# x loaded first, later weights held back, and the opening steps reordered in an attention and FFN layer

### What is the reference?

```python
def layer(x, W_K, W_Q, W_V, W_O, w1, w2, w3):      # x: (4, 1024, 256), 16 heads of 128, FFN 704
    n = layernorm(x)
    k, q, v = (einsum('ihd,bpd->biph', W, n) for W in (W_K, W_Q, W_V))
    scores = einsum('biph,biqh->biqp', k, q)
    masked = scores * tril - 1e10 * (1 - tril)
    attn = softmax(masked / sqrt(128))
    z = einsum('biqp,biph->biqh', attn, v)          # heads side by side: (4, 1024, 2048)
    x = x + einsum('df,bqf->bqd', W_O, z)
    n = layernorm(x)
    quant = lambda w: clip(round(w / (mean(abs(w)) + 1e-8)), -1, 1)
    hidden = sigmoid(n @ quant(w1).T) * (n @ quant(w2).T)
    return x + hidden @ quant(w3).T
```

### What does the change do?

The order of the loads is x (all four pieces), W_V, W_QK of head 0, mask, W_QK of head 1. Then the queue's engine waits until W_QK of head 0 has landed, and only then issues W_O, the residual rows and the FFN weights. TensorE transposes the third piece of x before the first V product instead of behind it. ACT writes the high parts of W_V and W_QK behind the first two pieces of x instead of before them. POOL makes all four reciprocal roots before the low part of W_V, instead of two before and two behind. VectorE writes the low part of the first V product behind those of the third and fourth pieces of x.

```diff
--- before.py
+++ after.py
@@ -67,7 +67,7 @@
 
 
 PE_BEFORE = [
-    ("L", 0, 0), ("L", 1, 0), ("V", 0, 0), ("L", 2, 0), ("L", 3, 0), ("QK", 0, 0), ("V", 0, 1), ("QK", 0, 1), ("QK", 0, 2),
+    ("L", 0, 0), ("L", 1, 0), ("L", 2, 0), ("V", 0, 0), ("L", 3, 0), ("QK", 0, 0), ("V", 0, 1), ("QK", 0, 1), ("QK", 0, 2),
     ("S", 0, 0), ("V", 0, 2), ("S", 0, 1), ("S", 0, 2), ("V", 0, 3), ("S", 0, 3), ("QK", 1, 0), ("QK", 1, 1), ("QK", 1, 2),
 ]
 PE_HEAD = [
@@ -86,7 +86,7 @@
     ("DN", 1, 4), ("DN", 1, 5),
 ]
 ACT_BEFORE = [
-    ("L", 0, 0), ("L", 1, 0), ("V", 0, 0), ("L", 2, 0), ("L", 3, 0), ("QK", 0, 0), ("V", 0, 1), ("QK", 0, 1), ("QK", 0, 2),
+    ("L", 0, 0), ("L", 1, 0), ("WV", 0, 0), ("WQK", 0, 0), ("L", 2, 0), ("V", 0, 0), ("L", 3, 0), ("QK", 0, 0), ("V", 0, 1), ("QK", 0, 1), ("QK", 0, 2),
     ("S", 0, 0), ("V", 0, 2), ("S", 0, 1), ("S", 0, 2), ("V", 0, 3), ("QK", 1, 0), ("S", 0, 3), ("QK", 1, 1), ("QK", 1, 2),
 ]
 ACT_HEAD = [
@@ -103,7 +103,7 @@
 ]
 DVE_BEFORE = [
     ("N", 0, 0), ("N", 1, 0), ("NA", 0, 0), ("N", 2, 0), ("NA", 1, 0), ("L", 0, 0), ("N", 3, 0), ("NA", 2, 0), ("L", 1, 0),
-    ("NA", 3, 0), ("V", 0, 0), ("L", 2, 0), ("L", 3, 0), ("V", 0, 1), ("QK", 0, 0), ("QK", 0, 1), ("S", 0, 0), ("QK", 0, 2),
+    ("NA", 3, 0), ("L", 2, 0), ("L", 3, 0), ("V", 0, 0), ("V", 0, 1), ("QK", 0, 0), ("QK", 0, 1), ("S", 0, 0), ("QK", 0, 2),
     ("V", 0, 2), ("S", 0, 1), ("S", 0, 2), ("S", 0, 3), ("QK", 1, 0), ("QK", 1, 1), ("R", 0, 0), ("V", 0, 3), ("S", 1, 0),
     ("QK", 1, 2),
 ]
@@ -377,14 +377,14 @@
                 else:
                     sp.dma_start(raw_qkv[:, raw[part]], wqkv[g][:, raw[part]]).then_inc(w_in[part], 16)
 
-            load_x(0)
-            load_x(1)
-            load_w("v", 0)
-            load_w("qk_0", 0)
-            load_x(2)
-            load_x(3)
+            for n in range(XN):
+                load_x(n)
+            for part in ("v", "qk_0"):
+                load_w(part, 0)
+            sp.dma_start(hidden_keys[:, S - DIAG:], mask).then_inc(mask_in, 16)
             load_w("qk_1", 0)
-            sp.dma_start(hidden_keys[:, S - DIAG:], mask).then_inc(mask_in, 16)
+
+            sp.wait_ge(w_in["qk_0"], 16)
             load_w("o", 0)
             sp.dma_start(stream[:, :, :], xq_blocks).then_inc(xq_in, 16)
             for i, w in enumerate((w1, w2)):
@@ -456,7 +456,7 @@
                 hold(ln_eps, n + 1)
                 gp.tensor_tensor(rstd[:, at], var_eps[:, at], minus_half[:, at], ALU.pow).then_inc(ln_rstd, 1)
 
-            for n in range(XN // 2):
+            for n in range(XN):
                 norm_scale(n)
             for g in range(NG):
 
@@ -464,9 +464,6 @@
                 if g >= 2:
                     hold(pj_done, PJ_AT["V", g - 2, 3] + 1)
                 split(raw_qkv[:, 2 * QKW:], flat(w_v[g % 2, "hi"]), flat(w_v[g % 2, "lo"]), split_at(g, "v"))
-                if g == 0:
-                    for n in range(XN // 2, XN):
-                        norm_scale(n)
                 for i in range(HG):
                     part = f"qk_{i}"
                     hold(w_in[part], 16 * (g + 1))
@@ -490,13 +487,15 @@
         def _(act):
             sc = nc.scalar
 
-            act.wait_ge(w_in["v"], 16)
-            sc.activation(w_v[0, "hi"][:, :, :].rearrange("p a b -> p (a b)"), raw_qkv[:, 2 * QKW:], ACT.Copy).then_inc(w_hi, 1)
-            act.wait_ge(w_in["qk_0"], 16)
-            sc.activation(w_qk[0, "hi"][:, :, :, :].rearrange("p a b c -> p (a b c)"), raw_qkv[:, 0:QKW], ACT.Copy).then_inc(w_hi, 1)
-
             for kind, h, i in ACT_STEPS:
-                if kind == "L":
+                if kind == "WV":
+                    act.wait_ge(w_in["v"], 16)
+                    sc.activation(w_v[0, "hi"][:, :, :].rearrange("p a b -> p (a b)"), raw_qkv[:, 2 * QKW:], ACT.Copy).then_inc(w_hi, 1)
+                elif kind == "WQK":
+                    act.wait_ge(w_in["qk_0"], 16)
+                    sc.activation(w_qk[0, "hi"][:, :, :, :].rearrange("p a b c -> p (a b c)"), raw_qkv[:, 0:QKW],
+                                  ACT.Copy).then_inc(w_hi, 1)
+                elif kind == "L":
                     act.wait_ge(ln_turned, h + 1)
                     sc.activation(ln_out("hi", h), by_tile(ln_bank(h)), ACT.Copy).then_inc(ln_hi, 1)
                 elif kind == "QK":
```

### Where does the old version spend its time?

One profiled execution on the slowest core, in us unless ns is written; L12 is line 12 of the kernel. 1 busy time (PEld: TensorE's weight loads), 2 busy tenths in 40 slices (PEclk: granted clock), 3 DMA queues, 4 the chain that ended last, 5 costly groups with the idle time before them and its releaser, 6 DMA issues.

```text
span 325.5 us, 5555 instructions; the slowest of 8 cores (324.7 to 325.5 us)
## 1 busy us (share of the span) xinstructions
PE 313.7 (96%) x2050; PEld 286.3 (88%) x2050; DVE 224.0 (69%) x459; ACT 171.7 (53%) x347; POOL 101.3 (31%) x94
## 2 busy tenths in 40 slices
PE   6599999999999999999999999999999999999995
PEld 6588899999998989999999999998999999998895
DVE  4755666777676667677776767676767677777874
ACT  1345557574745545555545455464555554565452
POOL 3653602020601029920895059621502020000100
PEclk9699999999999999999999999999999999999999
DMA  6982111010110100120102110210100000000001
GB/s 161 305 267 68 45 54 33 2 32 0 49 50 2 32 3 33 31 67 0 34 0 67 32 32 3 65 34 0 34 0 0 2 1 3 0 0 3 2 0 64
DMA packets 8218, 13.13 MB, mean 40 GB/s; under 512 B 704, under 2 KB 3584, under 8 KB 8192
## 3 DMA queue, kind: packets, MB, share of 16 engines
q1 hardware_dynamic: 8192, 12.78, 13.5%
HBM read 12.26 MB, written 0.52 MB: 39 GB/s over the span
## 4 chain that ended last, share of the span: by engine, by line
PE 90%; DVE 4%; DMA 2%; ACT 1%; issue 1%; POOL 1%; SPq 1%; DVEq 0%; POOLq 0%; ACTq 0%
PE scores L667 37%; PE pj_bank L667 20%; PE z_bank L756 16%; PE turned L734 10%; PE scores L789 3%; DMA x_all<-xk 2%; PE turned L799 2%; DVE normed L591 1%; DVE stream L631 1%; DVE stats L580 1%; POOL rstd L457 0%; PE scores L688 0%; DVE probsT_lo L562 0%; ACT probs L518 0%; SPq L378 0%
## 5 line engine op out<-in xcount | busy, mean ns | idle before, releaser
L610 DVE CUSTOM_DVE_ANT_0 scores<-scores,hidden_keys 128x256 f32<-128x256 f32 (+1 forms) x64 | 53.2, 833 | 26.5 <-PE scores L667 26.2
L525 ACT ACTIVATE probsT_hi<-turned 128x512 fp32r<-128x512 f32 (+2 forms) x81 | 46.3, 573 | 42.0 <-PE turned L734 41.8
L562 DVE TENSOR_TENSOR probsT_lo<-turned,probsT_hi 128x512 fp32r<-128x512 f32 (+2 forms) x81 | 52.7, 653 | 12.1 <-ACT probsT_hi L525 10.6
L518 ACT ACTIVATE probs<-scores,neg_max 128x256 f32<-128x256 f32 (+1 forms) x64 | 50.7, 793 | 3.8 <-DVE neg_max L610 3.4
L734 PE MATMUL turned<-ident,probs 128*128 128x128 f32 x320 | 46.0, 273 | 0.0
L756 PE MATMUL z_bank<-probsT_hi,v_hi 128*128 128x256 f32 (+7 forms) x128 | 40.5, 317 | 0.0
L756 PE MATMUL z_bank<-probsT_hi,v_lo 128*128 128x256 f32 (+7 forms) x128 | 40.0, 312 | 0.0
L756 PE MATMUL z_bank<-probsT_lo,v_hi 128*128 128x256 f32 (+7 forms) x128 | 40.0, 312 | 0.0
L512 ACT ACTIVATE v_hi<-pj_bank 128x512 fp32r<-128x512 f32 x32 | 19.2, 599 | 39.3 <-PE pj_bank L667 39.0
L667 PE MATMUL scores<-xT_hi,w_qk_hi 128*128 128x512 f32 x96 | 38.2, 398 | 0.5 <-ACT probs L518 0.5
L667 PE MATMUL pj_bank<-w_v_hi,xT_hi 128*128 128x256 f32 x128 | 38.0, 297 | 0.4 <-DVEq L641 0.4
(11 more groups left out here) (110 smaller groups left out, 683.0 us busy)
## 6 DMA issues: line engine op xcount, KB each, us to landing
raw_qkv<-wqkv SPq DMA_DIRECT2D x24, 256.0 KB, 2.7
raw_o<-wo SPq DMA_DIRECT2D x8, 256.0 KB, 2.6
raw_ff<-w SPq DMA_DIRECT2D x2, 704.0 KB, 10.3
x_all<-xk SPq DMA_DIRECT2D x4, 256.0 KB, 4.9
raw_ff<-w SPq DMA_DIRECT2D x1, 640.0 KB, 11.3
stream<-xq SPq DMA_DIRECT2D x1, 512.0 KB, 9.7
out<-stream SPq DMA_DIRECT2D x2, 256.0 KB, 2.2
hidden_keys<-mask SPq DMA_DIRECT2D x1, 128.0 KB, 7.8
```

What stands on the lines that cost most here:

```text
L518: sc.activation(probs[h % 2][:, PROBS_AT[i]:PROBS_AT[i + 1]], scores[i % 2][:, 0:keys_of(i)], ACT.Exp, bias=neg_max[:, h, i:i + 1], scale= ...
L525: sc.activation(probsT["hi"][:, n % PT_RING, cols], turned[n % 2][:, cols], ACT.Copy).then_inc(t_hi, 1)
L562: ve.tensor_tensor(dst, src, hi.bitcast(f32), ALU.subtract).then_inc(done, 1)
L610: ve.tensor_tensor_reduce(out=tile, in0=tile, in1=hidden_keys[:, S - keys_of(i):], scale=1.0, scalar=LARGEST, op0=ALU.add, op1=ALU.min, ac ...
```

### What were the times without the change?

| | before |
|---|---|
| median of 2 runs | 326.99 us (326.85 to 327.12) |
| profiled execution | 327.27 us |
| its span, slowest core (core 5) | 325.5 us |
| spans of all cores | 324.7 to 325.5 us |
| TensorE matmul busy | 313.7 us, 96% of the span |
| VectorE, ScalarE, POOL busy | 224.0, 171.7, 101.3 us |
| ACT high part of a V product; VectorE low part (means) | 0.599 us; 0.688 us |
| mean granted TensorE clock | 0.988 |
| chain that ended last | PE 90%, DVE 4%, DMA 2%, ACT 1%, POOL 1% |

### What happened to the run time?

The kernel needs nearly the same time, 0.49% more.

| | before | after |
|---|---|---|
| median | 327.12 us (326.85 to 327.41, 8 runs) | 328.59 us (328.15 to 329.55, 9 runs) |
| ratio after / before | | 1.0049, 95% interval 1.0037 to 1.0061 |
| profiled execution; span of the slowest core | 327.27; 325.5 us (core 5) | 328.27; 326.5 us (core 1) |
| spans of all cores | 324.7 to 325.5 us | 325.5 to 326.5 us |
| TensorE matmul busy | 313.7 us | 314.2 us |

A forecast was written before the change was run, and what follows sets the result against it. It took TensorE as the bound, with 90% of the chain of waits, so shifts of the start pass to the end. +1.45 - 1.1 - 0.43 + 0.65 gave about +0.6 us: 327.6 us, range 325.8 to 328.9.

The forecast's parts named there:

- the start passes on to the end at full size: In steady state, TensorE busy in nine tenths of every slice: a shift of the start reaches the end undiminished.
- the held loads: Later loads, issued only after the wait for W_QK of head 0: needed late, so counted at nothing.
- the third piece of x lands near 7.4 us: At the start, the piece takes W_V's place in the queue and lands near 7.4 us instead of 9.55.
- The fourth root: On POOL, the fourth reciprocal root, which ended at 14.30 us, would end near 12.2 us.
- POOL's order holds the first V product back: All four roots precede W_V's low part, which ends near 13.6 us; the first V product starts 1.45 us later.
- 1.1 us of transposes and 0.43 us of idle time: On TensorE behind the first V product: these transposes, now ahead of it, and idle before the last ones drop out.
- new wait of 0.65 us: VectorE takes the first V product's low part behind the last transposes: 2.1 us against 1.43 us of TensorE work.
- a clock still low would take that time instead: On TensorE, if the clock is still low then, the products take the time of the new 0.65 us wait.
- The way to end not slower: TensorE's 3.78 us gap before the second transposes shrinks to about 1 us, clock stays 2.4 GHz: ends at 325.8 us.

The follow-up runs named there:

- the smaller filling: The changed kernel with ten more idle matmuls on TensorE, 4, 3 and 3 behind the transposes of the first three pieces of x: 328.4 us, ratio 1.0034.

### Why the prediction had the direction right and one term too small

The main cause: from the start of the first K product to that of the second V product every core lost about 1 us (1.49 to 2.47 us in the mean), for two reasons that lie side by side. VectorE writes the low part of the first V product only behind those of the last pieces of x, and the second V product needs it; and TensorE's granted clock was still at 1.2 GHz. Each is enough by itself. With VectorE's order put back, cores whose clock stayed low still took 2.71 us for that stretch; with ten idle matmuls in TensorE's gaps instead, cores that kept 2.4 GHz still took 2.40 us; with the order put back and fourteen idle matmuls, all eight took 1.47 or 1.48 us. The kernel took 328.59 us with the order put back alone, as the changed one did (328.59), 328.4 with the ten idle matmuls alone, and 326.36 with both taken away, 0.2% under the kernel before. Part of this is the slowest core's doing: the mean of the eight spans fell by 0.5 us with the order alone, by 1.2 with the idle matmuls alone and by 2.4 with both. The idle matmuls' share came from the first V product, which then ran at 2.4 GHz; two of eight cores lost the clock again and held the kernel's time up. What the early x should have brought was used up before that: the third piece landed 2.1 us sooner, and the first K product began at 16.69 us instead of 16.63.

Point by point:

- That the start passes on to the end at full size held: the rest of the kernel took 302.4 us before and 302.6 us after on the slowest cores, and 302.5 and 302.4 us in the mean of all cores. So the held loads, counted at nothing, cost nothing that can be seen.
- That the third piece of x lands near 7.4 us held: 7.42 us on the slowest core. The fourth root ended at 11.46 + 0.71 = 12.17 us (said: 12.2).
- That POOL's order holds the first V product back held: on POOL, W_V's low part ended at 13.39 us (said: 13.6), the product began at 13.54; in the mean of the cores it came 1.37 us later (said: 1.45). With that split moved one place forward, on ScalarE and on POOL, the kernel took 327.96 us.
- Behind the first V product 1.1 us of transposes and 0.43 us of idle time should drop out. They came to 1.3 us in the mean: from the end of the first V product, 2.7 us after its start, to the first K product it was 1.99 us before and 0.69 after. On the slowest core before and the slowest after it was 2.25 and 0.71, the 1.5 us that was said.
- The step that was mis-sized is the "new wait of 0.65 us" of the second V product, which needs the low part of the first. The stretch grew by 0.98 us in the mean, and by 0.93 (1.47 to 2.40) where the clock was kept and the order alone made it. The prediction counted ScalarE's and VectorE's three operations with 0.1 us of gaps; the trace has 0.38 us from the start of the first K product (16.95) to the start of ScalarE's copy (17.33) alone, and the second V product at 19.40, 2.45 us behind it. That a clock still low would take that time instead held: the two don't add, but only both undone gives it back.
- Summed over the cores: +1.37 - 1.30 + 0.98, and 0.06 from there to the first scores, is +1.1 us, where +0.6 was said. The medians differ by 1.47 us, over twice the forecast, so that 327.6 us was 1.0 us low. The other 0.4 us lies in the spread of the cores and in the pair that was profiled, whose times differ by only 1.00 (328.27 against 327.27). Over all executions on record the mean of the eight spans went from 324.9 to 326.2 us, by 1.3, and the slowest core's from 325.4 to 326.9, by 1.5. So some 0.2 us come from cores that lie further apart after the change, a term that the forecast did not have; the device time stayed 1.8 us above the slowest span.
- The way to end not slower, that TensorE's longest gap shrinks to about 1 us and the clock stays at 2.4 GHz, did not come about: that gap, ahead of the second transposes, fell from 3.78 us to 1.89, and the clock still fell, between 8 and 10 us on the slowest core. And a kept clock would have given less than the 1.2 us under the kernel before that was said: the six cores that kept it with the ten idle matmuls had spans of 324.3 to 325.1 us, against 324.7 to 325.5 before, as their second V product still waited for the low part.

The Trainium skill, "TensorE: Matmul & The Clock Gate", section "Part 1: The HAM clock gate", says that the throttled clock is the default and that sustained activity releases it. This case's traces agree: on the slowest cores the clock came back only behind the first V product, both before (product from 12.16 us, clock back near 17.4) and after (from 13.54 us, back near 18.7). Over the cores, worked out from the mean clock of each 2 us, it was back between 14.8 and 17.4 us before, and between 16.2 and 19.3 after on the seven whose records show it, while the first K product began at 16.6 and 16.7 us in the mean. That the first V product ran at 1.2 GHz before as well cost next to nothing there: with ten idle matmuls ahead of it in the kernel before, the product was done over 1 us sooner, TensorE then waited 2.03 us on the slowest core, the clock fell in that gap on four of eight cores, and the kernel took 328.76 us.

### What carries over to other kernels?

When a load is moved forward, follow what is pushed back in each engine's fixed list, and count it on the path up to the next step that all engines share; here POOL's four roots ahead of W_V and VectorE's two pieces of x ahead of a V product used up 2 us of earlier data. Two costs that overlap can each look worthless when one is taken away alone, so undo them together before calling either harmless, and look at every core, as the slowest one can hide a gain on the others. And put TensorE's unavoidable gap where the work behind it is off the path: a stage that ran slowly while it would have waited anyway was almost free here, the same clock one stage later was not.

### What did the runs show of the hardware?

- Whether the clock falls differs from core to core on one program: with the smaller filling six of eight cores kept 2.4 GHz and two lost it near 14 us; across the changed kernel's eight cores the first K product up to the second V product took 2.35 to 2.70 us.
- The granted clock of the records can miss a drop: core 2 of the changed kernel reads 1.00 from 8 to 20 us, while the matmuls of its first V product last 0.41 us each, as on the cores that read 0.50, against 0.28 us in the second V product.
- VectorE stands still beside POOL: the fourth `normed` pair took 2.62 us beside POOL's two subtractions (12.20 us), the second and third 0.70 and 0.71, while the subtractions kept their 1.26 and 1.32 us. The Trainium skill, "SBUF — State Buffer", section "SBUF: two separate sides", calls the port pair that the two share an exclusive lock, held for a whole instruction; the trace agrees. Here it cost nothing, since the transposes behind it waited for the first V product; with W_V's split moved forward it took some of the gain. In the kernel before the same thing lay on the chain that ended last: its fourth pair, from 14.34 us, took 1.97 us beside POOL's low part of W_QK (14.27 us, 1.27), and the last transposes waited for it.
